# Attention's output stage: row normalisation on ScalarE, whole-chunk multiply and add on VectorE

## The diff under test

ScalarE gets a task `normalize`: with one operation per tile it computes rstd * y + row_shift, where row_shift = -mean * rstd comes from a small VectorE operation, `make_shift`. VectorE's two sets of four row operations (`center`, `normalize`) are replaced by `finish_rows`: one multiply by the gain and one add of the bias, each over the whole chunk of 128 x 1024. In VectorE's list the routing of chunk c-2 and the slots of chunk c-3 now stand between the moments and `finish_rows`. In ScalarE's list `normalize` stands behind `evacuate_xrT` and ahead of `second_half`.

```diff
@@ -1485,7 +1485,7 @@
         y, xr = ([sb(f"{n}{i}", [P, CT, D]) for i in range(2)] for n in ("y", "xr"))
         stats, mv = ([sb(f"{n}{i}", [P, CT, k]) for i in range(2)] for n, k in (("stats", 6), ("mv", 2)))
         var, rstd = ([sb(f"{n}{i}", [P, CT]) for i in range(2)] for n in ("var", "rstd"))
-        xrT = sb("xrT", [P, HALVES, CW])
+        xrT, row_shift = sb("xrT", [P, HALVES, CW]), sb("row_shift", [P, 2, CT])
         gps, yps, xps = (ps(n, [P, HALVES, CW]) for n in ("gps", "yps", "xps"))
         tps, lps = ps("tps", [P, CW]), ps("lps", [P, CW])
 
@@ -1495,7 +1495,7 @@
         gate_psum, th_ready, og_ready, y_psum, y_ready = (sem("gate_psum"), sem("th_ready"), sem("og_ready"),
                                                           sem("y_psum"), sem("y_ready"))
         stats_done, ln_stats, var_done, rstd_ready = sem("stats_done"), sem("ln_stats"), sem("var_done"), sem("rstd_ready")
-        yg_ready, xr_ready = sem("yg_ready"), sem("xr_ready")
+        yg_ready, xr_ready, shift_ready, zn_ready = sem("yg_ready"), sem("xr_ready"), sem("shift_ready"), sem("zn_ready")
         topi_done, routed, marked, rank_psum = sem("topi_done"), sem("routed"), sem("marked"), sem("rank_psum")
         counted, pads_ready, filled, delta_ready, exp_ready = (sem("counted"), sem("pads_ready"), sem("filled"),
                                                                sem("delta_ready"), sem("exp_ready"))
@@ -1602,6 +1602,16 @@
                         act.wait_ge(lg_psum, c)
                     nc.scalar.activation(xrT[:], xps[:], ACT.Copy).then_inc(xrT_ready, 1)
 
+                def normalize(c):
+                    act.wait_ge(shift_ready, c + 1)
+                    act.wait_ge(rstd_ready, c + 1)
+                    act.wait_ge(y_ready, 2 * (c + 1))
+                    if c >= 2:
+                        act.wait_ge(xr_ready, CT * (c - 1))
+                    for t in range(CT):
+                        nc.scalar.activation(xr[c % 2][:, t], y[c % 2][:, t], ACT.Identity, bias=row_shift[:, c % 2, t:t + 1],
+                                             scale=rstd[c % 2][:, t:t + 1]).then_inc(zn_ready, 1)
+
                 def first_half(c):
                     evacuate_outT(c, 0)
 
@@ -1613,7 +1623,7 @@
                         act.wait_ge(gbh_made, 1)
                     gate(c)
 
-                steps((first_half, 3), (biased_gate, 2), (evacuate_xrT, -1), (second_half, 3))
+                steps((first_half, 3), (biased_gate, 2), (evacuate_xrT, -1), (normalize, 0), (second_half, 3))
                 fill_behind(act, range(1, E8, 2))
                 act.wait_ge(delta_ready, 1)
                 nc.scalar.activation(delta[:], delta[:], ACT.Exp).then_inc(exp_ready, 1)
@@ -1630,6 +1640,8 @@
                                                    op0=ALU.add, op1=ALU.mult).then_inc(og_ready, 1)
 
                 def residual(c):
+                    if c >= 2:
+                        dve.wait_ge(zn_ready, CT * (c - 1))
                     for bank in range(2):
                         dve.wait_ge(y_psum, 2 * c + bank + 1)
                         nc.vector.scalar_tensor_tensor(
@@ -1648,20 +1660,22 @@
                     for t in range(CT):
                         nc.vector.bn_aggr(mv[c % 2][:, t], stats[c % 2][:, t]).then_inc(ln_stats, 1)
 
-                def center(c):
+                def make_shift(c):
+                    dve.wait_ge(rstd_ready, c + 1)
                     dve.wait_ge(ln_stats, CT * (c + 1))
+                    if c >= 2:
+                        dve.wait_ge(zn_ready, CT * (c - 1))
+                    nc.vector.scalar_tensor_tensor(out=row_shift[:, c % 2], in0=mv[c % 2][:, :, 0], scalar=-1.0, in1=rstd[c % 2][:],
+                                                   op0=ALU.mult, op1=ALU.mult).then_inc(shift_ready, 1)
+
+                def finish_rows(c):
                     if c == 0:
                         dve.wait_ge(loaded, 16 * 5)
-                    for t in range(CT):
-                        nc.vector.scalar_tensor_tensor(out=xr[c % 2][:, t], in0=y[c % 2][:, t], scalar=mv[c % 2][:, t, 0:1],
-                                                       in1=n1g[:], op0=ALU.subtract, op1=ALU.mult).then_inc(yg_ready, 1)
-
-                def normalize(c):
-                    dve.wait_ge(rstd_ready, c + 1)
-                    dve.wait_ge(yg_ready, CT * (c + 1))
-                    for t in range(CT):
-                        nc.vector.scalar_tensor_tensor(out=src_sb[:, CT * c + t], in0=xr[c % 2][:, t], scalar=rstd[c % 2][:, t:t + 1],
-                                                       in1=n1b[:], op0=ALU.mult, op1=ALU.add).then_inc(xr_ready, 1)
+                    dve.wait_ge(zn_ready, CT * (c + 1))
+                    nc.vector.tensor_tensor(xr[c % 2][:], xr[c % 2][:], bc(n1g[:], 1, [P, CT, D]), ALU.mult).then_inc(yg_ready, 1)
+                    dve.wait_ge(yg_ready, c + 1)
+                    nc.vector.tensor_tensor(src_sb[:, CT * c:CT * (c + 1)], xr[c % 2][:], bc(n1b[:], 1, [P, CT, D]),
+                                            ALU.add).then_inc(xr_ready, CT)
 
                 def route(c):
                     dve.wait_ge(lg_psum, c + 1)
@@ -1712,7 +1726,7 @@
                 dve.wait_ge(constants_made, CONSTANTS)
                 dve.wait_ge(gate_loaded, 32)
                 nc.vector.tensor_scalar(gbh[:], gb[:], 0.5, None, ALU.mult).then_inc(gbh_made, 1)
-                steps((residual, 0), (apply_gate, 1), (moments, 0), (center, 0), (slots, -3), (normalize, 0), (route, -2))
+                steps((residual, 0), (apply_gate, 1), (moments, 0), (slots, -3), (make_shift, 0), (route, -2), (finish_rows, 0))
                 count = lps[:, 4 * CT * E8:4 * CT * E8 + E8]
                 dve.wait_ge(counted, 1)
                 nc.vector.tensor_tensor(pad_i[:], count, base[:], ALU.add).then_inc(pads_ready, 1)
```

## What the kernel has to compute

```python
gate = jax.nn.sigmoid(out @ gate_w + gate_b)
attn = out * gate @ out_w
x = _ln(src + attn, n1_g, n1_b)          # (x - mean) / sqrt(var + eps) * g + b, per token
xr = x.reshape(-1, d)
logits = xr @ moe_gate_w + moe_gate_b
top_v, top_i = jax.lax.top_k(logits, 2)
chosen = jnp.max(top_i, axis=-1)         # the one expert that each token goes to
```

## Baseline

| what | value |
|---|---|
| time, median of 3 runs | 1917.64 us (1911.63 to 1920.36) |
| profiled execution | 1912.33 us, its span 1910.6 us |
| VectorE busy, whole span | 1235.0 us (65%) |
| ScalarE busy, whole span | 973.8 us (51%) |
| TensorE matmul busy, whole span | 1682.8 us (88%) |
| stretch 1085 to 1164 us of the span (79 us): busy TensorE, VectorE, ScalarE | 71.00, 69.48, 19.64 us |
| granted TensorE clock in that stretch | 0.95 of full speed |
| times between the starts of the gated products (L1629) of chunks 1 to 7 | 9.57, 10.44, 10.44, 10.72, 10.97, 10.71 us |
| four row operations of L1656, and of L1663 | 1.67 us each time |

### Its profile

The page is one execution under the profiler, slowest core; times in us unless marked ns, Lnnn a source line. Parts: engine busy times, 40 slices in busy tenths (PEclk is TensorE's granted clock), DMA queues, the critical chain, the costliest instruction groups (busy, mean ns, idle before and its releaser), DMA issues. The chain is left out here.

```text
span 1910.6 us, 29155 instructions
## 1 busy us (share of the span) xinstructions
PE 1682.8 (88%) x10228; PEld 790.3 (41%) x10228; DVE 1235.0 (65%) x2122; ACT 973.8 (51%) x1811; POOL 579.6 (30%) x637
## 2 busy tenths in 40 slices
PE   7899799899999999999999794899548997629997
PEld 4566454222222222222222374576434664215555
DVE  7444459788888888888883286566494554682222
ACT  5323154588888888888888330344375332202221
POOL 5200163343221211122111235466566000113533
PEclk9999999899999999999999896899879999758999
DMA  5000069532222222322200622222320000531542
GB/s 149 1 2 1 20 200 325 184 71 41 40 40 41 40 40 51 58 51 41 40 1 2 229 71 92 56 66 68 105 58 1 1 2 1 181 112 43 143 115 33
DMA packets 112864, 134.70 MB, mean 71 GB/s; under 512 B 18673, under 2 KB 88689, under 8 KB 112465
## 3 DMA queue, kind: packets, MB, share of 16 engines
q1 hardware_dynamic: 102016, 114.33, 22.2%
q0 software_dynamic: 9552, 17.97, 3.9%
q10 hardware_dynamic: 1152, 0.54, 0.1%
HBM read 78.60 MB, written 54.06 MB: 69 GB/s over the span
## 5 line engine op out<-in xcount | busy, mean ns | idle before, releaser
L1096 DVE TENSOR_REDUCE sa_mhalf<-sa_a 128x2 f32<-128x1024 f32 x512 | 604.2, 1221 | 85.5 <-PE sa_a L1308 83.7
L1241 ACT ACTIVATE sa_e<-sa_b 128x512 f32<-128x512 f32 x683 | 383.5, 601 | 76.9 <-PE sa_b L1341 76.9
L1351 PE MATMUL sa_b2o<-sa_e,sa_v 128*17 128x512 f32 x2048 | 270.3, 600 | 0.0
L1241 ACT ACTIVATE sa_e<-sa_b2o 128x512 f32<-128x512 f32 x341 | 205.0, 601 | 41.5 <-PE sa_b2o L1341 41.5
L1341 PE MATMUL sa_b<-sa_q,sa_k 112*128 112x512 bf16 x468 | 163.7, 389 | 2.7 <-ACT sa_e L1241 2.7
L1044 POOL TENSOR_TENSOR sa_rden<-sa_o_rows,sa_minus_one 128x16 f32<-128x16 f32 x32 | 93.1, 2908 | 178.1 <-ACT sa_o_rows L1224 178.1
L255 DVE TENSOR_REDUCE xa_mx<-xa_rows 128x16 f32<-128x1024 f32 x64 | 78.3, 1223 | 92.1 <-PE xa_rows L626 91.7
L1308 PE MATMUL sa_a<-sa_k,sa_q 48*128 48x512 bf16 x704 | 113.2, 389 | 13.4 <-DVE sa_mhalf L1096 13.4
L1033 POOL CAST sa_negm<-sa_neg 16x128 bf16<-16x128 f32 x32 | 9.4, 293 | 349.7 <-issue 339.0
L500 ACT ACTIVATE xa_pT<-xa_cols 128x1024 f32<-128x1024 f32 x64 | 62.1, 1022 | 80.8 <-PE xa_cols L658 80.8
L1341 PEld LDWEIGHTS sa_b<-sa_q,sa_k 112*128 112x128 bf16 x468 | 40.7, 97 | 151.1 <-ACT sa_e L1241 130.1
(11 more groups left out here) (345 smaller groups left out, 2953.8 us busy)
## 6 DMA issues: line engine op xcount, KB each, us to landing
k_parts<-sa_parts SPq DMA_DIRECT2D x96, 128.0 KB, 2.2
tc_w<-in_L_ffn_W SPq DMA_DIRECT2D x24, 512.0 KB
sa_q<-q_parts SPq DMA_DIRECT2D x44, 192.0 KB, 5.5
sa_k<-k_parts SPq DMA_DIRECT2D x44, 192.0 KB, 5.8
q_parts<-sa_parts SPq DMA_DIRECT2D x16, 384.0 KB, 3.4
ex_xg<-expert_in SPq DMA_DIRECT2D x39, 132.0 KB
v_groups<-sp_vt SPq DMA_DIRECT2D x8, 544.0 KB, 4.7
sa_v<-v_groups SPq DMA_DIRECT2D x16, 272.0 KB, 7.5
```

Source lines behind the costliest of these rows:

```text
L1096: nc.vector.tensor_reduce(mhalf[a % 2][:, half, head:head + PAIRED + 1:PAIRED, t], aps[a_slot(use)][:], axis=X, op=ALU.max).then_inc(a_use ...
L1241: nc.scalar.activation(ex[(KT * n + kt) % (LAG + 1)][:, head], bps[use % 3], ACT.Exp, scale=SCALE).then_inc(b_used, 1)
L1351: last = nc.tensor.matmul(ops[32 * head:32 * head + VW], vs[s][:, kt, head], ex[(KT * n + kt) % (LAG + 1)][:, head], start=(kt == 0), stop ...
```

## Measured

The kernel now needs 0.99% more time.

The changed kernel takes 1936.12 us (median of 4 runs, 1934.65 to 1936.42) against 1917.64 us before: a ratio of 1.0099, with a 95% interval from 1.0075 to 1.0124. It is slower by 18.5 us by the medians. The profiled execution has a span of 1934.7 us, 24.1 us more than the one before.

A forecast was written before the change was run, and what follows sets the result against it. The prediction took a ring of waits between VectorE's gated products to bound the attention output stage: 13.9 us lost over six steps plus 0.8 in the last two, about 14.7 us, ending at 1932.3 us. Forecast 1932 us, range 1923 to 1938 us.

The forecast's parts named there:

- this ring: Attention output stage, between VectorE's gated products: waits through gate matmuls, Tanh, xrT copy, normalising, multiply and add; 12.96 us a step.
- four normalised tiles: ScalarE's part of each step between gated products: normalising four rows takes about 2.0 us.
- multiply and add 2.47 us: VectorE's two whole-chunk operations after ScalarE's normalising: 2.45 us of each step.
- The residual's 1.26 us: VectorE, last term of each step, after the two whole-chunk operations: 1.26 us for the residual.
- the term of 3.71 us from the first gate matmul to the Tanh: TensorE's gate matmuls in each step: 3.71 us from the first of them until the Tanh.
- VectorE's wait for rstd: Last two steps, without gate matmuls: VectorE waits for GpSimd's rstd, which centring used to cover; 0.8 us more.
- the part behind the stage: After the attention output stage: nothing there overlaps with it, so the stage's loss moves the kernel's end by about 14.7 us.
- The way to the other side: Attention output stage: ScalarE reaches the rows before routing ends, 0.8 us comes off each of eight chunks, 6.4 us, for 1911 us.
- VectorE sets the pace of the later steps: Attention output stage before the change: VectorE busy almost throughout, TensorE close behind with 0.79 us idle in the step shown.

## Review

### Why the prediction was right in its range and where it missed

The main cause of the slowdown is a ring of waits that the change closes in the attention output stage. ScalarE normalises a chunk only behind the Tanh of the same step, the Tanh waits for the gate matmuls, those wait for VectorE's gated product, and VectorE can't reach its next gated product before it has multiplied and added the rows that ScalarE normalises. A second cost comes with it: TensorE, idle for longer in the ring, ran the gate matmuls in part at half its clock. Of the 25.75 us that the six steps between gated products gained, 13.69 us are the ring and 12.06 us the clock. The numbers that show it: the six steps took 88.60 us instead of 62.85 us; with 4 to 8 extra matmuls a step that filled TensorE's wait and kept its clock up they took 76.54 us; and with VectorE's multiply and add moved behind its next product, and nothing else altered, they took 62.84 us and the whole kernel 1917.85 us, a ratio of 1.0007 to the kernel before (0.9991 to 1.0023). With ScalarE's normalising moved ahead of the Tanh the kernel took 1917.07 us.

- The prediction named this ring and gave it 12.96 us a step, and in the first step about 12.0 (9.57 and 2.4 us more, with no reason given; the trace shows that ScalarE has no xrT to copy there), 13.9 us more than before over the six. That was right: with extra matmuls that kept TensorE's clock up, the steps were 12.07 and 12.84 to 12.91 us, 13.69 us more than before. The sizes taken from rows held: four normalised tiles 2.07 us (forecast about 2.0), multiply and add 2.47 us from start to next start (forecast 2.45). The residual's 1.26 us stands in no row: the rows of before show 1.21 us from its start to the product's, and the changed kernel 1.20.
- The step that failed was the term of 3.71 us from the first gate matmul to the Tanh, which let the gate matmuls keep the 3.67 us that they took before. A longer ring leaves TensorE idle ahead of them: 2.18 to 3.94 us instead of at most 1.57 us. Their clock then was granted at the half level for part of their run, and they took 5.33 to 6.65 us. As they lie in the ring, that is added to five of the six steps: 12.06 us together, nearly as much as the ring itself. The Trainium skill says in "TensorE: Matmul & The Clock Gate", What's actually happening, that the throttled state is the default and that activity releases it; the trace agrees, as the same matmuls with extra ones ahead of them took 3.70 us at a granted clock of 1.00 over the step.
- The last two steps and the end of the stage were to cost 0.8 us for VectorE's wait for rstd. The wait is there (0.74 us in each), but from the last gated product to the expert counts it took 33.2 us against 33.7 us before: nothing was lost. That the lighter operations paid for it was not tested.
- The prediction took the part behind the stage to keep its length. By the profiles it gave back 2.2 us (758.8 us from the last gated product to the end of the span, against 761.0), so the spans differ by 24.1 us. The medians differ by 18.5 us only, as the profiled run of the kernel before took 1912.33 us, 5.3 us less than the median of 1917.64 us from which the forecast was counted. So a missing 12 us on one side, and a shorter part behind and a high base on the other, brought 1936.12 us, near the forecast of 1932 us and inside its range of 1923 to 1938 us. The nearness is partly luck.
- The way to the other side, on which routing hides the normalising and 6.4 us come off, asked that ScalarE reach the rows before the routing ends. With its task moved ahead of the Tanh it did, and even so nothing came off (ratio 1.0013, 0.9994 to 1.0032): TensorE's matmuls fill these steps almost wholly, so lighter work on VectorE has nothing to shorten. The prediction held that VectorE sets the pace of the later steps before the change; but in the fourth and fifth of them TensorE was busy for 10.70 us of 10.70 and 10.93 of 11.00, and VectorE for 10.11 and 10.16 us, and only in the last was TensorE the less busy of the two (9.91 and 10.10 us of 10.70).

The length of ScalarE's four operations agrees with the Trainium skill, "ScalarE: Activation LUTs", What ACT_TABLE_LOAD costs: an ACTIVATE with immediates takes 186 ns and 0.833 ns an element, each pointer operand adds about 93 ns, and neighbours overlap by about 93 ns. An estimate from that page for 256 elements with two pointer operands is 585 ns for one and 2.06 us for four. In the changed kernel the median of one is 597 ns and four take 2.07 us.

### What to carry to other kernels

When a task moves to another engine, ask what stands ahead of it in that engine's list in the same step, and follow those waits back: if they return to the engine that will wait for the moved task, a ring has closed, and its length sets the step, however idle the new engine is. Moving the consumer one step later, or the task ahead of the one that closes the ring, opens it again: here each brought the kernel back to its old time within the intervals, which reach 0.23% and 0.32% above it. And whatever lengthens a step lengthens TensorE's idle time: if TensorE's next work lies in the ring, count it at half the clock as well as at the full one.

### What the runs showed of the hardware that was not expected

**The clock depends on more than the idle time just ahead.** In the kernel with ScalarE's normalising moved ahead of the Tanh, the last gate matmuls took 5.37 us after only 0.53 us of idle time, while with fewer extra matmuls a gap of 0.88 us was followed by 3.70 us. In the first case narrow routing matmuls of 8 and 32 columns filled the 2 us before the gap, but so they did in the kernel before, where a gap of 0.79 us behind them was followed by 3.67 us. In the second layer the same gap of 2.9 us was followed by eight slow projections in three profiles and by eight fast ones in the other three, as the next paragraph tells. The runs don't settle what decides; that stays open.

**The second attention has two lengths.** From the last transposes of the expert stage to the last query projections it took 117.0, 117.3 and 117.0 us in the profiles of the kernel before, of the one that normalises ahead of the Tanh and of the one that multiplies and adds one step later, and 111.5, 110.5 and 110.2 us in the changed kernel, the one with 14 and 6 extra matmuls and the one with 8 and 4. The timeline of VectorE shows the place. Before the change:

```profile
1453.04 1.22 DVE L255 TENSOR_REDUCE xa_mx<-xa_rows 128x16 f32<-128x1024 f32 x1 [5.15 <-PE xa_rows L626]
1454.30 2.41 DVE L258 COPY xa_mxr<-xa_mx 128x128 f32<-128x128 f32 x1
1456.63 2.32 DVE L333 SCALAR_TENSOR_TENSOR xa_xshift<-xa_mv,xa_rstd 128x4 f32<-128x4 f32 x1
```

After it:

```profile
1478.63 1.23 DVE L255 TENSOR_REDUCE xa_mx<-xa_rows 128x16 f32<-128x1024 f32 x1 [3.45 <-PE xa_rows L626]
1479.89 0.34 DVE L258 COPY xa_mxr<-xa_mx 128x128 f32<-128x128 f32 x1
1480.12 0.15 DVE L333 SCALAR_TENSOR_TENSOR xa_xshift<-xa_mv,xa_rstd 128x4 f32<-128x4 f32 x1
```

The copy and the tiny shift, 0.34 and 0.15 us of work, took 2.41 and 2.32 us where GpSimd had just begun a row of additions of 2.3 us each (at 1454.27 us before, at 1481.54 us after, when both were over). The Trainium skill, "SBUF — State Buffer", SBUF: two separate sides, says that VectorE and GpSimd share a pair of ports, which, where both need it, the first of them holds for a whole instruction; the durations fit that. The maximum (L255) came 1.7 us earlier after the change, counted from the last addition to x that precedes it, and the query projections ahead of it show why. Before and after the change:

```profile
1446.56 5.29 PE L602 MATMUL xa_cols<-xa_xnT,c_wts 128*128 128x512 f32 x8
```

```profile
1473.85 3.60 PE L602 MATMUL xa_cols<-xa_xnT,c_wts 128*128 128x512 f32 x8
```

The granted clock was 0.84 from 1442 to 1453 us of the kernel before and 1.00 from 1469 to 1478.6 us of the changed one. TensorE had been idle for 2.9 us ahead of the transposes that precede these projections in all six profiles; the projections took 5.29, 5.67 and 5.29 us in the three long ones and 3.60 us in each of the three short ones. GpSimd's additions started 9.3 us after that last addition to x in both. So by these rows a lower clock made VectorE's copy and shift late, and late they met GpSimd's additions: the shift took 2.32 us in the three long profiles and 0.15 us in the short ones. Each kernel has one profile, and why the clock was lower in three of them is open.

Behind the last gated product the kernel with 8 and 4 extra matmuls was about 6.8 us shorter than the kernel before (754.2 against 761.0 us), which is what this place gave back. How often each length occurs in the runs without a profile isn't known. It doesn't explain why 24.1 us between the profiled spans are 18.5 us by the medians, as the profiled run of the kernel before had the longer form and still was under its median; that stays open.
